# Layer norm statistics of two rows per bn_stats, and a selection matrix from one tensor_tensor, in a three-layer graph network kernel

## The chip, the cores and the metric

The kernel runs on one core of one Trainium2 chip. The metric is the device time of one launch in microseconds (us); lower is better. A core has five engines that run side by side and wait for each other only through semaphores. In the profile they are PE (TensorE, matrix products; PEld is its weight load), DVE (VectorE, elementwise work), ACT (ScalarE, activations), POOL (GpSimd, here only the issuer of indirect DMAs) and SP (SyncE, the issuer of the other DMAs).

## The reference, cut to what matters

A graph has 50,000 nodes with 128 float32 features each and 25,000 edges, sorted by destination. Two graph layers without edge features, a layer norm, one layer with edge features, and a layer norm follow each other:

```python
def gin(x, W1, b1, W2, b2):                    # stages A and B
    agg = segment_sum(x[src], dst, 50000)      # add each edge's source row to its destination
    return relu((x + agg) @ W1 + b1) @ W2 + b2
h = relu(gin(x, W1a, b1a, W2a, b2a))           # stage A
h = relu(gin(h, W1b, b1b, W2b, b2b))           # stage B
x = layernorm(x + h)                           # over the 128 features of a node
logits = x[src] @ Ws + bs + x[dst] @ Wd + bd + edge_attr @ Wa + ba     # stage C
msg = sigmoid(logits) * (x[src] @ Wm + bm)
agg = segment_sum(msg, dst, 50000)
y = x + silu(concat([x, agg]) @ W1 + b1) @ W2 + b2
out = layernorm(x + (layernorm(y) * gamma + beta))
```

The layer norms use the mean and the variance of 128 numbers, with 1e-5 added to the variance.

## The kernel before, in words

**Tiles.** The nodes are cut into 98 groups of 512. In SBUF a group is a tile of 128 partitions x 4 rows (`J = 4`) x 128 features: partition p holds nodes 4p to 4p+3. A group is cut into three spans of partitions (0 to 42, 43 to 85, 86 to 127; `SPANS`, `K = 3`), each with up to 128 edges that end in it.

**Edges.** POOL fetches the source rows of a span's 128 edges with one indirect DMA (`by_index`, L916), so a group has three gathers in stages A and B (`xsrc`), and six in stage C (`xsrc` and `xdst`). Which rows they fetch stands in `index`, which DVE copies out four groups ahead (`stage_index`, L394). POOL has no other work in the stages. The sum over edges is a matrix product with a selection matrix `sel` of 128 edges x 512 nodes: `sel[e, node]` is 1 where edge e ends in that node. DVE builds it with one comparison per span (`build`, L405): the constant `local_node` (172 numbers: 4 x 43) against one number per partition, `dst_local`, that says where this edge goes. `sel` has two buffers. In stages A and B it is built two groups ahead, in stage C one.

**Stages.** A, B and C each run through all groups before the next begins, since the next stage's gathers read rows that this one writes to DRAM (`h1`, `x1`). In a stage, every engine runs one step per group, in an order written out by hand, with work of several groups in one step: `group_at(r, u, lag)` is the group `lag` steps back, and the steps are unrolled over 8 groups (`BODY`) in a loop. After the last gather of a stage, the groups still in the pipeline are worked off (four to nine steps).

**Layer norm.** `row_stats` (L413) makes bn_stats of each of the group's four rows: from 128 numbers the instruction gives the count, the mean and the sum of squared deviations of the even and of the odd elements, apart. `moments` makes mean and variance of these six numbers, in five instructions in three parts (L427 to L429, L432, L435), for a pair of groups at once (8 columns in B; in C 16, of the two layer norms). `Scales` then makes 1/sqrt with 12 small instructions that each wait for the one before (the links, L458 to L468), and they are spread between DVE's larger instructions: behind each comparison of `sel`, between the four bn_stats, and so on. The last link makes the offset `off`. ACT applies the scale and the offset (L832). This work of a pair falls mainly in odd steps (u = 1, 3, 5, 7).

**DVE's step in C** (`step_c`): `hid` (L605, waits for ACT's sigmoid), `index`, the three comparisons, `norm*gamma` (L618), `y` (L623, waits for PE), `norm+beta` (L627), bn_stats of y, the second residual (L594), `msgT` (L601), bn_stats of the second residual.

Of the kernel before, what the change touches and what calls it, by code (L numbers as in the profile page):

```python
# [7 lines left out]
I32 = mybir.dt.int32  # L8
# [5 lines left out]
EPS = 1e-5  # L14
# [3 lines left out]
P = 128  # L18
# [6 lines left out]
SLOTS = 4  # L25
SPANS = [(0, 43), (43, 86), (86, P)]
K = len(SPANS)
WIDTH = J * 43
BLOCKS = -(-GROUPS * K // P)
ROW = 200  # L30
ROWS = E // ROW
# [40 lines left out]
def gnn_kernel(nc, t, out):  # L72

    ctx = ExitStack()
    with ctx:
        def sb(name, shape, dt=F32):
            return ctx.enter_context(nc.sbuf_tensor(name, shape, dt))
# [7 lines left out]
        def slot_sems(name, slots=SLOTS):  # L85
# [13 lines left out]
        o += BLOCKS  # L99
        ends_part = consts[:, o:o + BLOCKS]  # L100
        o += BLOCKS
        local_node = consts[:, o:o + WIDTH].rearrange("p (j q) -> p j q", j=J)
        o += WIDTH
        ident = consts[:, o:o + P]

# [60 lines left out]
        outt = [sb(f"outt{u}", [P, J, D]) for u in range(SLOTS)]  # L166
        index = [sb(f"index{u}", [P, 2, K], I32) for u in range(SLOTS)]
        src_idx, dst_idx = ([i[:, c, :] for i in index] for c in range(2))
        sel = [sb(f"sel{s}", [P, J, P]) for s in range(2)]
        hT = [sb(f"hT{s}", [P, J, P]) for s in range(2)]  # L170
        hid = [sb(f"hid{s}", [P, J, P]) for s in range(2)]

# [23 lines left out]

        PAIR = 2 * J
        LN = [{"stats": sb(f"stats{p}", [P, 2, PAIR, 6]), "rest": sb(f"rest{p}", [P, 2 * PAIR]), "half": sb(f"half{p}", [P, 2 * PAIR], I32),
               **{part: sb(f"{part}{p}", [P, 2 * PAIR]) for part in ("sum", "dif", "var", "rstd", "off")}} for p in range(2)]  # L200

        banks = [ctx.enter_context(nc.psum_tensor(f"bank{b}", [P, GROUP], F32)) for b in range(8)]

# [11 lines left out]
        def layer_sems(name, names):  # L215
            return {"name": name, **sems(name, names), "in": slot_sems(f"{name}_in", BODY),
                    "gathered": slot_sems(f"{name}_gathered"), "stored": slot_sems(f"{name}_stored")}

        GIN = "index built agg hT mm1 hid mm2 out"
        A = {**layer_sems("a", GIN + " y"), "x": x, "w1": weights["W1a"], "b1": bias["b1a"], "w2": weights["W2a"], "norm": False, "any": False, "no": 0}  # L220
        B = {**layer_sems("b", GIN + " y stats dif var chain"), "res": slot_sems("b_res", BODY),
             "x": h1, "w1": weights["W1b"], "b1": bias["b1b"], "w2": weights["W2b"], "b2": brow_bf["b2b"], "norm": True, "any": False, "no": 1}
        C = {**layer_sems("c", "index built edgeT srcT dstT attT logits gatemm gate msgT msgmm msg xT xTs sumT aggT w1 sig hid w2 y "
                          "stats dif var norm ga gb y2 stats2 chain out"),
             "att": slot_sems("c_att"), "res": slot_sems("c_res", BODY), "x": x1, "any": False, "no": 2}

        A_any, B_any, C_any = ({**L, "any": True} for L in (A, B, C))
# [14 lines left out]
        def number(r, u):  # L242
            return r * BODY + u
# [68 lines left out]
        def _(dve):  # L312
# [83 lines left out]
            def build(group, L, only=None):  # L396

                if group is None or L["any"]:
                    return
                r, u = group  # L400
                for k, (p0, p1) in enumerate(SPANS):
                    if only is not None and k != only:
                        continue
                    goes_to = dst_local[:, bass.ds(number(r, u) * K + k, 1)]
                    last = v.tensor_scalar(sel[u % 2][:, :, p0:p1], local_node[:, :, 0:p1 - p0], goes_to, None, ALU.is_equal)  # L405
                if only in (None, K - 1):
                    last.then_inc(L["built"], 1)

            def row_stats(values, slot, u, n, done, between=lambda: None):
                for j in range(J):  # L410
                    if j > 0:
                        between()
                    last = v.bn_stats(ln_of(u)["stats"][:, n, (u % 2) * J + j, :], values[:, slot, j, :])  # L413
                last.then_inc(done, 1)

            def moments(pair, no, L, cols, waits, parts=(0, 1, 2)):

                if pair is None:
                    return  # L420
                ln = ln_of(pair[1])
                st = ln["stats"][:].rearrange("p n c s -> p (n c) s")[:, 0:cols]
                total, dif, var = (ln[part][:, 0:cols] for part in ("sum", "dif", "var"))
                if 0 in parts:
                    for name, value in waits:
                        dve.wait_ge(L[name], value)
                    v.tensor_tensor(total, st[:, :, 1], st[:, :, 4], ALU.add)  # L427
                    v.tensor_tensor(dif, st[:, :, 1], st[:, :, 4], ALU.subtract)
                    v.scalar_tensor_tensor(var, st[:, :, 2], D * EPS, st[:, :, 5], ALU.add, ALU.add).then_inc(L["dif"], 1)  # L429
                if 1 in parts:  # L430
                    dve.wait_ge(L["dif"], no * 2 - 1)
                    v.scalar_tensor_tensor(dif, dif, 0.25, dif, ALU.mult, ALU.mult).then_inc(L["dif"], 1)  # L432
                if 2 in parts:
                    dve.wait_ge(L["dif"], no * 2)
                    v.scalar_tensor_tensor(var, var, 1.0 / D, dif, ALU.mult, ALU.add).then_inc(L["var"], 1)  # L435

            class Scales:

# [6 lines left out]
                def go(self, links=1):  # L445
                    if self.group is None:
                        return
                    ln = ln_of(self.group[1])
                    c = slice(0, self.cols)
                    for _ in range(links):  # L450
                        n, self.at = self.at, self.at + 1
                        if n == 0:
                            for name, value in self.var_done:
                                dve.wait_ge(self.L[name], value)
                        else:
                            dve.wait_ge(self.L["chain"], self.no * LINKS - (LINKS - n))
                        if n == 0:
                            ins = v.tensor_single_scalar(ln["half"][:, c], ln["var"][:, c].bitcast(I32), 1, ALU.logical_shift_right)  # L458
                        elif n == 1:
                            ins = v.tensor_scalar(ln["rstd"][:, c].bitcast(I32), ln["half"][:, c], -1.0, float(0x5F3759DF), ALU.mult, ALU.add)  # L460
                        elif n == LINKS - 1:
                            ins = v.scalar_tensor_tensor(ln["off"][:, c], ln["sum"][:, c], -0.5, ln["rstd"][:, c], ALU.mult, ALU.mult)  # L462
                        elif n % 3 == 2:
                            ins = v.tensor_tensor(ln["rest"][:, c], ln["rstd"][:, c], ln["rstd"][:, c], ALU.mult)
                        elif n % 3 == 0:
                            ins = v.scalar_tensor_tensor(ln["rest"][:, c], ln["rest"][:, c], -0.5, ln["var"][:, c], ALU.mult, ALU.mult)
                        else:
                            ins = v.scalar_tensor_tensor(ln["rstd"][:, c], ln["rest"][:, c], 1.5, ln["rstd"][:, c], ALU.add, ALU.mult)  # L468
                        ins.then_inc(self.L["chain"], 1)
# [55 lines left out]
            def gin(L):  # L525
                def step(r, u):
# [19 lines left out]

                        waits.append(("out", upto(*normed)))
                    scales = Scales(ended, pairs_upto(*ended) if ended else 0, L, PAIR, waits, at=0 if odd else FIRST_LINKS)
                    ended_now = ended if odd else None
                    if last := group_at(r, u, 3):  # L550
                        lr, lu = last
                        dve.wait_ge(L["res"][lu], 16 * (lr + 1))
                        dve.wait_ge(L["mm2"], upto(lr, lu))
                        v.scalar_tensor_tensor(ysum[:, lu], by_j(banks[4 + lu % SLOTS]), 0.0, xres[lu][:], ALU.max, ALU.add).then_inc(L["y"], 1)
                    pairs = pairs_upto(*ended_now) if ended_now else 0
                    moments(ended_now, pairs, L, PAIR, [], parts=(1,))
                    if not odd:
                        scales.go()
                    if now := group_at(r, u, 0):

                        dve.wait_ge(L["agg"], upto(*now))
                    stage_index(group_at(r, u, -SLOTS), L)
                    moments(ended_now, pairs, L, PAIR, [], parts=(2,))
# [10 lines left out]
                    if odd:  # L574
                        scales.go(FIRST_LINKS - scales.at)
                    else:
                        moments(last, 0, L, PAIR, [("stats", upto(*last))] if last else [], parts=(0,))
                run(dve, step, 0, 5 if L["norm"] else 3)

            def step_c(C, r, u):
# [24 lines left out]
                elif now and not C["any"]:  # L606

                    dve.wait_ge(C["gathered"][0], 16 * 2 * K)
                moments(either, no, C, 2 * PAIR, [], parts=(1,))
                stage_index(group_at(r, u, -SLOTS), C)  # L610
                moments(either, no, C, 2 * PAIR, [], parts=(2,))
                for k in range(K):
                    build(nxt, C, k)
                    scales.go()
# [27 lines left out]
                    row_stats(y2, ou, old[1], 1, C["stats2"])  # L642
                if not odd:
                    waits = [(name, upto(*group)) for name, group in (("stats", last), ("stats2", old)) if group]
                    moments(last or old, 0, C, 2 * PAIR, waits, parts=(0,))

            def layers(A, B, C):
                if A["any"]:
# [469 lines left out]
```

## Time and profile before

| what | value |
|---|---|
| timed runs, median (lowest to highest) | 1625.71 us (1624.77 to 1625.81, 3 runs) |
| profiled execution, span from first to last instruction | 1622.5 us |
| lies around the span (median less span) | 3.2 us |
| stage A, first to last gather issue | 50.6 to 420.8 us |
| stage B | 434.2 to 801.1 us |
| stage C | 824.2 to 1573.2 us |
| busy, share of the span | PE 87%, DVE 76%, POOL 71%, ACT 63% |

The profiled execution has no time of its own in the record beside its span; the difference of 3.2 us to the median of the runs is start and end of the launch. A busy share over the whole span mixes three stages with different limits, so each stage is read by itself. Issue of a DMA by POOL counts as busy here; waits and register work don't.

### The profile page before, as it was taken

What the parts mean: (1) busy time and instruction counts of PE and PEld (TensorE: products, weight loads), DVE (VectorE), ACT (ScalarE), POOL (GpSimd) and SP (SyncE); (2) the same over time, 40 slices, a digit from 0 to 9 for tenths busy, and PEclk for the clock granted to TensorE, in tenths of its full rate; (3) what the DMA queues carried; (4) which work ended last, traced back from release to release, by engine and by line L of the source; (5) the groups of instructions that cost most, each with busy time, mean ns of one, the idle gap of its engine ahead of it and who ended that gap; (6) DMA issues with size and microseconds to landing.
All of it is one profiled execution on the core that took longest, in us unless ns stands there. A gap on an engine that the chain in (4) does not pass through costs nothing.

```text
span 1622.5 us, 34620 instructions
## 1 busy us (share of the span) xinstructions
PE 1414.1 (87%) x8347; PEld 1122.5 (69%) x8347; DVE 1225.9 (76%) x5000; ACT 1017.6 (63%) x2256; POOL 1150.6 (71%) x1203
## 2 busy tenths in 40 slices
PE   0588888888689989999949999999999999999991
PEld 0477767777567777777737777777777778777771
DVE  5355555555378888878826889999989999899997
ACT  0133333333247777767745788888888888888886
POOL 4577777777577777777557777777777777777760
PEclk9999999999899999999979999999999999999996
DMA  3466666666478888888634455454554555544541
GB/s 74 130 195 194 188 189 193 188 192 184 145 246 263 260 266 258 266 257 273 195 117 123 114 151 147 142 153 141 146 143 143 152 140 149 148 142 142 156 138 59
DMA packets 183581, 279.81 MB, mean 172 GB/s; under 512 B 36075, under 2 KB 76590, under 8 KB 183534
## 3 DMA queue, kind: packets, MB, share of 16 engines
q1 hardware_dynamic: 145326, 200.94, 38.8%
q0 software_dynamic: 38208, 78.38, 18.4%
q8 instruction: 14, 0.23, 0.1%
q14 instruction: 33, 0.27, 0.1%
HBM read 202.10 MB, written 77.07 MB: 172 GB/s over the span
## 4 chain that ended last, share of the span: by engine, by line
PE 31%; POOL 26%; DMA 18%; issue 16%; DVE 7%; ACT 1%; DVEq 1%; POOLq 0%; SPq 0%; ACTq 0%
POOL xsrc L916 16%; POOL xdst L916 10%; DMA xsrc<-in_x,index 8%; PE bank L719 6%; DMA xsrc<-h,index 5%; PE bank L751 3%; DMA xdst<-x,index 2%; PE bank L722 2%; PE bank L767 2%; PE bank L795 2%; PE bank L786 2%; PE bank L727 2%; PE bank L778 2%; PE bank L738 2%; PE bank L783 2%
## 5 line engine op out<-in xcount | busy, mean ns | idle before, releaser
L916 POOL DMA_INDIRECT xsrc<-x,index x294 | 278.0, 945 | 111.4 <-issue 85.0
L916 POOL DMA_INDIRECT xdst<-x,index x294 | 293.0, 997 | 89.7 <-issue 81.2
L916 POOL DMA_INDIRECT xsrc<-in_x,index x294 | 281.8, 958 | 103.1 <-issue 67.0
L916 POOL DMA_INDIRECT xsrc<-h,index x294 | 278.5, 947 | 101.8 <-issue 79.9
L832 ACT ACTIVATE outt<-ysum,off,rstd 128x128 f32<-128x128 f32 x784 | 324.8, 502 | 13.2 <-DVE off L462 13.2
L719 PE MATMUL bank<-sel,xsrc 128*128 128x172 f32 (+1 forms) x1176 | 219.7, 323 | 101.7 <-DMA xsrc<-in_x,index 59.0
L413 DVE BATCH_NORM_STATS2 stats<-ysum 128x6 f32<-128x128 f32 x1176 | 277.3, 280 | 0.2
L719 PEld LDWEIGHTS bank<-sel,xsrc 128*128 128x128 f32 x1176 | 178.3, 192 | 126.5 <-issue 88.9
L405 DVE TENSOR_SCALAR sel<-consts,dst_local 128x172 f32<-128x172 f32 (+1 forms) x882 | 255.2, 320 | 0.2 <-issue 0.2
L846 ACT ACTIVATE hid<-bank,col_b1a 128x512 f32<-128x512 f32 x98 | 67.4, 688 | 261.6 <-PE bank L727 261.6
L530 DVE COPY hT<-bank 128x512 f32<-128x512 f32 x98 | 67.8, 692 | 176.6 <-PE bank L722 176.6
L832 ACT ACTIVATE norm<-ysum,off,rstd 128x128 f32<-128x128 f32 x392 | 160.3, 482 | 0.0
L846 ACT ACTIVATE hid<-bank,col_b1b 128x512 f32<-128x512 f32 x98 | 67.4, 687 | 113.0 <-PE bank L727 111.9
L738 PEld LDWEIGHTS bank<-W2a,hid 128*128 128x128 f32 x784 | 103.7, 193 | 47.0 <-issue 46.9
L738 PEld LDWEIGHTS bank<-W2b,hid 128*128 128x128 f32 x784 | 104.0, 193 | 35.3 <-issue 32.5
L795 PEld LDWEIGHTS bank<-sel,msg 128*128 128x128 f32 x588 | 95.4, 189 | 46.9 <-issue 46.9
L394 DVE COPY index<-edge_nodes 128x6 int32 (+1 forms) x300 | 63.5, 214 | 79.2 <-PE bank L722 68.1
L722 PE MATMUL bank<-consts,xin 128*128 128x128 f32 x784 | 119.5, 275 | 0.0
L895 ACT ACTIVATE gate<-bank,gate_bias 128x384 f32<-128x384 f32 x98 | 57.0, 581 | 94.3 <-PE bank L782 94.3
L767 PEld LDWEIGHTS bank<-W,hid 128*128 128x128 f32 x784 | 103.1, 192 | 3.9
L738 PE MATMUL bank<-W2a,hid 128*128 128x128 f32 x784 | 104.1, 276 | 0.0
L738 PE MATMUL bank<-W2b,hid 128*128 128x128 f32 x784 | 104.0, 276 | 0.0
(119 smaller groups left out, 3085.5 us busy)
## 6 DMA issues: line engine op xcount, KB each, us to landing
xin<-in_x SPq DMA_DIRECT2D x98, 256.0 KB, 3.3
h<-outt SPq DMA_DIRECT2D x98, 256.0 KB, 2.2
xin<-h SPq DMA_DIRECT2D x98, 256.0 KB, 3.2
xres<-in_x SPq DMA_DIRECT2D x98, 256.0 KB, 3.5
x<-outt SPq DMA_DIRECT2D x98, 256.0 KB
xin<-x SPq DMA_DIRECT2D x98, 256.0 KB, 2.8
out_dram<-outt SPq DMA_DIRECT2D x98, 256.0 KB, 3.0
xatt<-in_edge_attr SPq DMA_DIRECT2D x294, 64.0 KB
```

What stands on the lines that cost most here:

```text
L394: v.tensor_copy(index[u % SLOTS][:], edge_nodes[:, :, bass.ds(number(r, u) * K, K)]).then_inc(L["index"], 1)
L405: last = v.tensor_scalar(sel[u % 2][:, :, p0:p1], local_node[:, :, 0:p1 - p0], goes_to, None, ALU.is_equal)
L413: last = v.bn_stats(ln_of(u)["stats"][:, n, (u % 2) * J + j, :], values[:, slot, j, :])
L530: v.tensor_copy(hT[u % 2][:], by_j(banks[u % 2])).then_inc(L["hT"], 1)
L719: te.matmul(acc[:, :, p0:p1], xsrc[u % SLOTS][:, k, :], sel[u % 2][:, :, p0:p1], start=(k == 0), stop=False)
L722: last = te.matmul(acc[:, j, :], xin[u][:, j, :], ident, start=L["any"], stop=(L["any"] or j == J - 1), is_transpose=True)
L738: last = te.matmul(acc[:, j, :], hid[s][:, j, :], L["w2"][:], start=not L["norm"], stop=(not L["norm"] or j == J - 1))
L767: ins = te.matmul(acc[:, j, :], hid[0][:, j, :], weights["W2"][:], start=False, stop=(j == J - 1))
L795: ins = te.matmul(by_j(banks[6])[:, :, p0:p1], msg[:, k, :], sel[u % 2][:, :, p0:p1], start=False, stop=(k == K - 1))
L832: last = a.activation(into, value[:, j, :], ACT.Identity, bias=ln["off"][:, c:c + 1], scale=ln["rstd"][:, c:c + 1])
L846: a.activation(hid[s][:], by_j(banks[2 + s]), ACT.Relu, bias=L["b1"][:, 0:1]).then_inc(L["hid"], 1)
L916: g.indirect_dma_start(dest, None, rows, bass.IndirectOffsetOnAxis(ap=index, axis=0)).then_inc(done, 16)
```

## The change

There are two parts.

1. `row_stats` makes one bn_stats of two rows. Its input is the two rows interleaved (`"p e f -> p f e"`): first element of row one, first of row two, second of row one, and so on. "Even" and "odd" are then the two rows, and each triple of the result is a row's own count, mean and sum of squares. Four bn_stats of 128 elements become two of 256, `moments` becomes one tensor_scalar (`variance`), and the semaphore `dif` with its waits is gone. `off` is made from the mean in `stats`.
2. `build` makes the whole selection matrix with one tensor_tensor. Its inputs are `local_node`, repeated for the three spans, and the three numbers of `dst_local`, each repeated 172 times; both lie in SBUF. For this the third span is 43 wide too, and `sel` has 129 columns per row instead of 128 (the last is not read).

```diff
-        local_node = consts[:, o:o + WIDTH].rearrange("p (j q) -> p j q", j=J)
+        local_node = consts[:, o:o + WIDTH].rearrange("p (k j q) -> p k j q", k=1, j=J).to_broadcast([P, K, J, STEP])
...
-        sel = [sb(f"sel{s}", [P, J, P]) for s in range(2)]
+        sel = [sb(f"sel{s}", [P, J, K * STEP]) for s in range(2)]
...
-                for k, (p0, p1) in enumerate(SPANS):
-                    if only is not None and k != only:
-                        continue
-                    goes_to = dst_local[:, bass.ds(number(r, u) * K + k, 1)]
-                    last = v.tensor_scalar(sel[u % 2][:, :, p0:p1], local_node[:, :, 0:p1 - p0], goes_to, None, ALU.is_equal)
                 if only in (None, K - 1):
-                    last.then_inc(L["built"], 1)
+                    into = sel[u % 2][:].rearrange("p j (k q) -> p k j q", k=K)
+                    goes_to = dst_local[:, bass.ds(number(r, u) * K, K)].rearrange("p (k j q) -> p k j q", j=1, q=1).to_broadcast([P, K, J, STEP])
+                    v.tensor_tensor(into, local_node, goes_to, ALU.is_equal).then_inc(L["built"], 1)
 
             def row_stats(values, slot, u, n, done, between=lambda: None):
-                for j in range(J):
-                    if j > 0:
+                for h in range(J // 2):
+                    if h > 0:
                         between()
-                    last = v.bn_stats(ln_of(u)["stats"][:, n, (u % 2) * J + j, :], values[:, slot, j, :])
+                    two_rows = values[:, slot, 2 * h:2 * h + 2, :].rearrange("p e f -> p f e")
+                    last = v.bn_stats(ln_of(u)["stats"][:, n, (u % 2) * (J // 2) + h, :], two_rows)
                 last.then_inc(done, 1)
 
-            def moments(pair, no, L, cols, waits, parts=(0, 1, 2)):
+            def row_moments(ln, cols):
+                by_row = ln["stats"][:].rearrange("p n c (e s) -> p (n c e) s", s=3)
+                return by_row[:, 0:cols, 1], by_row[:, 0:cols, 2]
+
+            def variance(pair, L, cols, waits):
...
-                if 0 in parts:
-                    for name, value in waits:
-                        dve.wait_ge(L[name], value)
-                    v.tensor_tensor(total, st[:, :, 1], st[:, :, 4], ALU.add)
-                    v.tensor_tensor(dif, st[:, :, 1], st[:, :, 4], ALU.subtract)
-                    v.scalar_tensor_tensor(var, st[:, :, 2], D * EPS, st[:, :, 5], ALU.add, ALU.add).then_inc(L["dif"], 1)
-                if 1 in parts:
-                    dve.wait_ge(L["dif"], no * 2 - 1)
-                    v.scalar_tensor_tensor(dif, dif, 0.25, dif, ALU.mult, ALU.mult).then_inc(L["dif"], 1)
-                if 2 in parts:
-                    dve.wait_ge(L["dif"], no * 2)
-                    v.scalar_tensor_tensor(var, var, 1.0 / D, dif, ALU.mult, ALU.add).then_inc(L["var"], 1)
+                for name, value in waits:
+                    dve.wait_ge(L[name], value)
+                squares = row_moments(ln, cols)[1]
+                v.tensor_scalar(ln["var"][:, 0:cols], squares, 1.0 / D, EPS, ALU.mult, ALU.add).then_inc(L["var"], 1)
...
-                            ins = v.scalar_tensor_tensor(ln["off"][:, c], ln["sum"][:, c], -0.5, ln["rstd"][:, c], ALU.mult, ALU.mult)
+                            ins = v.scalar_tensor_tensor(ln["off"][:, c], row_moments(ln, self.cols)[0], -1.0, ln["rstd"][:, c], ALU.mult, ALU.mult)
```

DVE's order changes; the other engines run the same instructions. First place: DVE, stage C, inside the loop, an odd step from its `index` to `norm*gamma`. (`half`, `rstd`, `rest` are the links of `Scales`.) Before:

```order
L394 COPY index<-edge_nodes 128x6
L435 SCALAR_TENSOR_TENSOR var<-var,dif 128x16
L405 TENSOR_SCALAR sel<-consts,dst_local 128x4x43
L458 TENSOR_SCALAR half<-var 128x16
L460 TENSOR_SCALAR rstd<-half 128x16
L405 TENSOR_SCALAR sel<-consts,dst_local 128x4x42
L464 TENSOR_TENSOR rest<-rstd 128x16
L618 TENSOR_TENSOR norm<-norm,gamma 128x512
```

The rows of the sequencer alone, and the second of the two equal comparisons, which stands between `half` and `rstd`, are left out here. With the change:

```order
L395 COPY index<-edge_nodes 128x6
L451 TENSOR_SCALAR half<-var 128x16
L453 TENSOR_SCALAR rstd<-half 128x16
L405 TENSOR_TENSOR sel<-consts,dst_local 128x3x4x43
L457 TENSOR_TENSOR rest<-rstd 128x16
L605 TENSOR_TENSOR norm<-norm,gamma 128x512
```

The comparisons were one behind each of `var`, `half` and `rstd`; now the links `half` and `rstd` follow each other without anything between them, and one instruction of 516 elements stands where the third comparison stood. In an even step, which has no links, it stands straight behind `index` and straight ahead of `norm*gamma`.

Second place: DVE at the very end of the program, from the last bn_stats to the first links of the last pair. Before:

```order
L413 BN_STATS stats<-ysum 128x6 x4
L427 TENSOR_TENSOR sum<-stats 128x16
L428 TENSOR_TENSOR dif<-stats 128x16
L429 SCALAR_TENSOR_TENSOR var<-stats 128x16
L432 SCALAR_TENSOR_TENSOR dif<-dif 128x16
L435 SCALAR_TENSOR_TENSOR var<-var,dif 128x16
L458 TENSOR_SCALAR half<-var 128x16
L460 TENSOR_SCALAR rstd<-half 128x16
```

With the change:

```order
L412 BN_STATS stats<-ysum 128x6 x2
L428 TENSOR_SCALAR var<-stats 128x16
L451 TENSOR_SCALAR half<-var 128x16
L453 TENSOR_SCALAR rstd<-half 128x16
L457 TENSOR_TENSOR rest<-rstd 128x16
```

Two bn_stats and four small instructions are gone from this chain.

## Rows read from the trace of the kernel before

**Rows 1.** The page: busy us (share of the span) and instructions of each engine.
```profile
PE 1414.1 (87%) x8347; PEld 1122.5 (69%) x8347; DVE 1225.9 (76%) x5000; ACT 1017.6 (63%) x2256; POOL 1150.6 (71%) x1203
```

**Rows 2.** POOL's gathers by line, 60 to 1580 us: xcount | busy, mean ns | idle before.
```profile
L916 POOL DMA_INDIRECT xdst<-x,index x294 | 293.0, 997 | 89.7 <-issue 81.2 <-DVE index L394 8.5
L916 POOL DMA_INDIRECT xsrc<-h,index x294 | 278.5, 947 | 101.8 <-issue 79.9 <-DMA h<-outt 12.5 <-DVE index L394 9.4
L916 POOL DMA_INDIRECT xsrc<-x,index x294 | 278.0, 945 | 111.4 <-issue 85.0 <-DVE index L394 26.4
L916 POOL DMA_INDIRECT xsrc<-in_x,index x287 | 275.0, 958 | 87.4 <-issue 65.2 <-DVE index L394 22.2
```

**Rows 3.** Line L916, 60 to 1580 us: ns min/median/max, first and last start.
```profile
L916 POOL DMA_INDIRECT xsrc<-x,index x294: 940/944/1038, 824.2 to 1569.4; - x147
L916 POOL DMA_INDIRECT xdst<-x,index x294: 940/945/1403, 828.0 to 1573.2; - x147
```

**Rows 4.** POOL in order of time, 902 to 907 us (C): start, duration in us.
```profile
902.40 0.94 POOL L916 DMA_INDIRECT xsrc<-x,index  x1 [0.30 <-issue]
903.64 1.40 POOL L916 DMA_INDIRECT xdst<-x,index  x1 [0.30 <-issue]
905.35 1.31 POOL L916 DMA_INDIRECT xdst<-x,index  x1 [0.30 <-issue]
```

**Rows 5.** DVE in order of time, the same stretch.
```profile
902.07 0.75 DVE L605 SCALAR_TENSOR_TENSOR hid<-bank,col_b,sig 128x512 f32<-128x512 f32 x1 [0.17 <-ACT sig L872]
902.80 0.82 DVE L405 TENSOR_SCALAR sel<-consts,dst_local 128x172 f32<-128x172 f32 x3
903.54 0.68 DVE L618 TENSOR_TENSOR norm<-norm,gamma 128x512 f32<-128x512 f32 x1
905.15 0.68 DVE L627 TENSOR_TENSOR norm<-norm,beta 128x512 f32<-128x512 f32 x1
905.75 0.87 DVE L413 BATCH_NORM_STATS2 stats<-ysum 128x6 f32<-128x128 f32 x4
```

**Rows 6.** Busy time by stretch, C, 1000 to 1100 us: PE, PEld, DVE, ACT, POOL, PE clock.
```profile
1000.00:1100.00 100.00, 99.01 (x576) 77.77 (x575) 92.07 (x352) 84.66 (x198) 75.89 (x80) 1.00 0.50 146
```

**Rows 7.** DVE in order of time, C, two successive steps' first instruction.
```profile
1209.62 0.75 DVE L605 SCALAR_TENSOR_TENSOR hid<-bank,col_b,sig 128x512 f32<-128x512 f32 x1 [0.16 <-ACT sig L872]
...
1217.14 0.75 DVE L605 SCALAR_TENSOR_TENSOR hid<-bank,col_b,sig 128x512 f32<-128x512 f32 x1 [0.50 <-ACT sig L872]
```

**Rows 8.** Waits, all engines: us in total, times, longest.
```profile
PE bank L751 <- DMA xdst<-x,index: 33.7, 13, 22.3
```

**Rows 9.** DVE by line and shape, whole span: xcount | busy, mean ns | idle before.
```profile
L413 DVE BATCH_NORM_STATS2 stats<-ysum 128x6 f32<-128x128 f32 x1176 | 277.3, 280 | 0.2
L618 DVE TENSOR_TENSOR norm<-norm,gamma 128x512 f32<-128x512 f32 x98 | 66.6, 680 | 0.0
L464 DVE TENSOR_TENSOR rest<-rstd 128x16 f32<-128x16 f32 x153 | 25.1, 164 | 0.2
L464 DVE TENSOR_TENSOR rest<-rstd 128x8 f32<-128x8 f32 x147 | 22.8, 155 | 0.2
L427 DVE TENSOR_TENSOR sum<-stats 128x16 f32<-128x16 f32 x51 | 9.5, 186 | 5.0
L427 DVE TENSOR_TENSOR sum<-stats 128x8 f32<-128x8 f32 x49 | 8.7, 177 | 1.7
```

**Rows 10.** DVE in order of time, last steps of C, 1610 to 1615 us.
```profile
1612.54 0.87 DVE L413 BATCH_NORM_STATS2 stats<-ysum 128x6 f32<-128x128 f32 x4
1613.44 0.19 DVE L427 TENSOR_TENSOR sum<-stats 128x16 f32<-128x16 f32 x1
...
1614.27 0.17 DVE L458 TENSOR_SCALAR half<-var 128x16 int32<-128x16 int32 x1
```

**Rows 11.** Busy time by stretch, one of A and one of B; columns as in Rows 6.
```profile
200.00:300.00 100.00, 87.03 (x526) 70.21 (x527) 53.64 (x157) 31.63 (x53) 75.93 (x80) 1.00 0.63 189
600.00:700.00 100.00, 92.81 (x564) 74.01 (x563) 83.05 (x470) 72.12 (x161) 75.62 (x81) 0.98 0.84 264
```

More of the change, by code:

```diff
@@ L27 @@
 K = len(SPANS)
-WIDTH = J * 43
+STEP = 43
+WIDTH = J * STEP
 BLOCKS = -(-GROUPS * K // P)
@@ L198, in gnn_kernel @@
         PAIR = 2 * J
-        LN = [{"stats": sb(f"stats{p}", [P, 2, PAIR, 6]), "rest": sb(f"rest{p}", [P, 2 * PAIR]), "half": sb(f"half{p}", [P, 2 * PAIR], I32),
-               **{part: sb(f"{part}{p}", [P, 2 * PAIR]) for part in ("sum", "dif", "var", "rstd", "off")}} for p in range(2)]
+        LN = [{"stats": sb(f"stats{p}", [P, 2, PAIR // 2, 6]), "rest": sb(f"rest{p}", [P, 2 * PAIR]), "half": sb(f"half{p}", [P, 2 * PAIR], I32),
+               **{part: sb(f"{part}{p}", [P, 2 * PAIR]) for part in ("var", "rstd", "off")}} for p in range(2)]
         banks = [ctx.enter_context(nc.psum_tensor(f"bank{b}", [P, GROUP], F32)) for b in range(8)]
@@ L220, in gnn_kernel @@
         A = {**layer_sems("a", GIN + " y"), "x": x, "w1": weights["W1a"], "b1": bias["b1a"], "w2": weights["W2a"], "norm": False, "any": False, "no": 0}
-        B = {**layer_sems("b", GIN + " y stats dif var chain"), "res": slot_sems("b_res", BODY),
+        B = {**layer_sems("b", GIN + " y stats var chain"), "res": slot_sems("b_res", BODY),
              "x": h1, "w1": weights["W1b"], "b1": bias["b1b"], "w2": weights["W2b"], "b2": brow_bf["b2b"], "norm": True, "any": False, "no": 1}
         C = {**layer_sems("c", "index built edgeT srcT dstT attT logits gatemm gate msgT msgmm msg xT xTs sumT aggT w1 sig hid w2 y "
-                          "stats dif var norm ga gb y2 stats2 chain out"),
+                          "stats var norm ga gb y2 stats2 chain out"),
              "att": slot_sems("c_att"), "res": slot_sems("c_res", BODY), "x": x1, "any": False, "no": 2}
@@ L421, in moments @@
                 ln = ln_of(pair[1])
-                st = ln["stats"][:].rearrange("p n c s -> p (n c) s")[:, 0:cols]
-                total, dif, var = (ln[part][:, 0:cols] for part in ("sum", "dif", "var"))
-                if 0 in parts:
-                    for name, value in waits:
-                        dve.wait_ge(L[name], value)
-                    v.tensor_tensor(total, st[:, :, 1], st[:, :, 4], ALU.add)
-                    v.tensor_tensor(dif, st[:, :, 1], st[:, :, 4], ALU.subtract)
-                    v.scalar_tensor_tensor(var, st[:, :, 2], D * EPS, st[:, :, 5], ALU.add, ALU.add).then_inc(L["dif"], 1)
-                if 1 in parts:
-                    dve.wait_ge(L["dif"], no * 2 - 1)
-                    v.scalar_tensor_tensor(dif, dif, 0.25, dif, ALU.mult, ALU.mult).then_inc(L["dif"], 1)
-                if 2 in parts:
-                    dve.wait_ge(L["dif"], no * 2)
-                    v.scalar_tensor_tensor(var, var, 1.0 / D, dif, ALU.mult, ALU.add).then_inc(L["var"], 1)
+                for name, value in waits:
+                    dve.wait_ge(L[name], value)
+                squares = row_moments(ln, cols)[1]
+                v.tensor_scalar(ln["var"][:, 0:cols], squares, 1.0 / D, EPS, ALU.mult, ALU.add).then_inc(L["var"], 1)
             class Scales:
@@ L548, in step @@
                     scales = Scales(ended, pairs_upto(*ended) if ended else 0, L, PAIR, waits, at=0 if odd else FIRST_LINKS)
-                    ended_now = ended if odd else None
                     if last := group_at(r, u, 3):
@@ L554, in step @@
                         v.scalar_tensor_tensor(ysum[:, lu], by_j(banks[4 + lu % SLOTS]), 0.0, xres[lu][:], ALU.max, ALU.add).then_inc(L["y"], 1)
-                    pairs = pairs_upto(*ended_now) if ended_now else 0
-                    moments(ended_now, pairs, L, PAIR, [], parts=(1,))
                     if not odd:
@@ L562, in step @@
                     stage_index(group_at(r, u, -SLOTS), L)
-                    moments(ended_now, pairs, L, PAIR, [], parts=(2,))
                     nxt = group_at(r, u, -2)
@@ L576, in step @@
                     else:
-                        moments(last, 0, L, PAIR, [("stats", upto(*last))] if last else [], parts=(0,))
+                        variance(last, L, PAIR, [("stats", upto(*last))] if last else [])
                 run(dve, step, 0, 5 if L["norm"] else 3)
@@ L608, in step_c @@
                     dve.wait_ge(C["gathered"][0], 16 * 2 * K)
-                moments(either, no, C, 2 * PAIR, [], parts=(1,))
                 stage_index(group_at(r, u, -SLOTS), C)
-                moments(either, no, C, 2 * PAIR, [], parts=(2,))
                 for k in range(K):
@@ L644, in step_c @@
                     waits = [(name, upto(*group)) for name, group in (("stats", last), ("stats2", old)) if group]
-                    moments(last or old, 0, C, 2 * PAIR, waits, parts=(0,))
+                    variance(last or old, C, 2 * PAIR, waits)
             def layers(A, B, C):
```

## The prediction
> **What bounds the kernel now.** I read the busy shares first: PE 87%, DVE 76%, POOL 71% [rows 1]. No engine looks full, and DVE, which the change relieves, looks like a candidate. Next I read each engine by stage. The idle time ahead of POOL's gathers settles it: 87.4 us over 287 gathers in A and 89.7 over 294 in C are 0.305 us each, the same everywhere [rows 2]. The reader is to see that POOL never waits longer than this fixed 0.30; what is above it is the two stage changes (12.5 for `h` in B's row; 111.4 less 294 x 0.305, so 22, at the start of C). So POOL issues gather after gather, 0.944 + 0.305 = 1.249 us apart, through every stage. Three per group make 3.75 us in A and B, six make 7.49 in C. A needs 54% of DVE's time and B 83% [rows 11], and neither sets the pace there.
>
> In C there is a second bound. PE is 99% busy [rows 6], and two steps' first DVE instructions stand 1217.14 - 1209.62 = 7.52 us apart [rows 7], hardly more than POOL's 7.49. The stage itself runs at (1573.2 - 824.2) / 98 = 7.64 us per group [rows 3]. The difference is in the gathers' durations: most take 0.945, some up to 1.403 [rows 3], with a mean of 0.997 for `xdst` [rows 2], and PE then waits for their rows (33.7 us in 13 waits, of which 22.3 at the start) [rows 8].
>
> What stretches a gather stands side by side in time. `norm*gamma` starts at 903.54, a gather 0.10 behind it at 903.64, and this takes 1.40 instead of 0.94; `norm+beta` starts at 905.15, a gather at 905.35, and it takes 1.31 [rows 4, 5]. Both gathers were held until 0.56 to 0.57 us after the start of the DVE instruction (0.10 + 0.46; 0.20 + 0.37). Both instructions have two inputs in SBUF. The gather at 902.40 begins inside `hid` (902.07 to 902.82), of whose large inputs one is in PSUM, and takes its 0.94: it isn't held. So a tensor_tensor of 512 elements with both inputs in SBUF closes a window of 0.56 us in which no gather begins, and POOL, which has no slack, passes the delay on.
>
> **The change, part by part.**
>
> *Build, on DVE.* Three comparisons take 0.74 us in a row when nothing stretches them; here they run from 902.80 to the next start at 903.54 [rows 5]. The new instruction has 516 elements; its nearest rows are `norm*gamma`, 680 ns for 512 [rows 9], and `norm+beta` of the same size, behind which the next starts after 905.75 - 905.15 = 0.60 us [rows 5]. So DVE saves about 0.1 us per group. This is hidden: DVE has idle time in all stages.
>
> *Build, on POOL.* The new instruction is of the kind that holds gathers: both inputs are in SBUF. If its start falls evenly over the gathers' 1.249 us, a gather begins in its 0.56 us with a chance of 0.45 and is held 0.28 us in the mean: 0.125 us per build, 12.3 us per stage of 98 groups. The comparisons hold gathers now too, but less: against 0.944, the A gathers are stretched by 14 ns in the mean, 4.1 us in 294; the B ones by 3 ns, 0.9 us [rows 2]. So A becomes 8 us longer and B 11. Bounds: from below, the window holds nothing and today's cost goes too (-4 and -1); from above, the start falls always early in the window (0.5 us each, 49 us per stage). I take the even spread, as the builds follow the landing of a gather's rows, whose delay varies.
>
> In C an even spread of today's three such instructions (L618, L627, L594) would cost 3 x 12.3 = 37 us, with nothing for the comparisons. The rows say (0.997 - 0.944) x 294 = 15.6, plus 0.3 for `xsrc`: 43% of it [rows 2]. PE's 7.52 and POOL's 7.49 are so close that the gathers drift slowly against DVE, and stay long at places where they aren't held. Four windows at the same share cost 0.43 x 49 = 21, 5 more than now. Bounds: at best C runs at PE's 7.52, (7.64 - 7.52) x 98 = 12 less; at worst four evenly spread windows, 49 - 16 = 33 more.
>
> *bn_stats.* No row shows one of 256 elements. One of 128 takes 280 ns; four in a row take 0.87 us from the first start to the last end [rows 5], so the next can start after (0.87 - 0.28) / 3 = 0.195. Elements cost (680 - 280) / 384 = 1.04 ns [rows 9], so one of 256 should block 0.195 + 0.133 = 0.33, and two 0.66 instead of 0.78: 0.12 us saved per group and norm. From above: the input now jumps from row to row, 512 bytes at each element, and if each element cost twice its 1.04 ns, an instruction would block 0.60, and a pair 0.41 more than four now. The nearest rows with a stride are L427, which reads every sixth number: 177 ns for 8 columns and 186 for 16, 9 ns more, and L464 without stride 155 and 164, 9 ns more as well [rows 9]. A stride costs a fixed 22 ns there, and nothing per element, so I take 0.33.
>
> *Variance.* Five small instructions become one. Between other work that is about 4 x 0.09 us of DVE per pair, hidden in the stages. But links that stood behind a comparison or a bn_stats now follow each other directly and wait for each other, which gives part of it back in the steps with links; hidden too.
>
> *Where DVE isn't hidden.* After a stage's last gather nothing but the pipeline itself sets the end. In the last steps of C DVE works without a gap: from `sum` at 1613.44 to the first link at 1614.27 are 0.83 us [rows 10], and with one instruction and one wait this becomes about 0.20. Three pairs stand there in full and one in half: 3 x 0.63 + 0.4 = 2.3 us. Seven times four bn_stats save 0.12 each: 0.8. The same at the end of B, with one pair and links that now stand bare, saves about 0.4. A's end has no layer norm: nothing. Together -3.5 us.
>
> **Sum.** A +8, B +11, C +5, ends -3.5: +20.5 us on the profiled span of 1622.5, which gives 1643; with the 3.2 us around it, and so on the median of the runs (1625.7), **1646 us**, 1.3% slower. Without the C term, which is the least sure, it would be 1641. No other queue changes: SP's loads wait for DVE's `y` and PE as before, and no step is moved past a DMA.
>
> **The rivals.**
>
> *No hold (faster).* The new tensor_tensor doesn't stop the gathers, because its second input is three numbers repeated, or the hold in rows 4 and 5 has another cause. Then the comparisons' own holds go (A -4, B -1), C gets nearer to PE's 7.52 (-5 to -12), and the ends give -3.5: -14 to -20, 1608. It decides as soon as a build in A leaves gathers at 0.945. For it: no instruction of the trace has such an input; against it: three different lines with two SBUF inputs hold gathers and one with a PSUM input doesn't [rows 4, 5]. 
>
> *Gathers find the gaps.* The delayed gathers shift POOL against DVE until they begin between the windows: in A and B half of the even spread (+2, +5), in C PE's pace (-12), ends -3.5: -8, 1617. For it: today's C, with 43% of the even spread; against it: in A the landing of the rows moves by more than 0.1 us from group to group. If it holds in C only half, it is near no change. 0.13.
>
> *bn_stats at half rate (slower still).* Each element costs twice. A and B still hide it: B's DVE share goes from 83% to about 90%. In C DVE is 92% busy [rows 6], 7.05 us per group; two norms add 0.83, less 0.25 from the rest, gives 7.6, above POOL and PE, and with its waits 7.8 to 8.1: C +15 to +45. The ends gain nothing. With A +8 and B +11 this is +34 to +64, about 1675. The Trainium skill speaks for it: in "Advanced Engine Details and Errata", section SBUF Cachelines, a different 16-byte line at each access is penalized, and two accesses per line are needed to hide the latency; here every access changes the line. The rows L427 and L464 above, at 24 bytes of stride, show no such penalty per element. 0.08.
>
> **Chances and range.** The forecast 0.67, and its own range is 1632 to 1664 (C from -5 to +15, A and B between half and one and a quarter of the even spread). No hold 0.12, gaps 0.13, half rate 0.08. For 8 in 10 the range reaches down to 1616, which takes in more than half of the gaps case and leaves out no hold, and up to 1670, which leaves out most of half rate: about 0.2 outside. A difference of 0.2% (3 us) is about what a measurement of this kernel can tell from none. Faster: no hold 0.12 and most of the gaps, 0.07 of its 0.13: 0.19. Same: 0.05. Slower: 0.76.
>
> **What would show it.** In the profile after, each step has its row: A's and B's gathers with a mean of about 0.986 us (0.944 + 12.3 / 294) instead of 0.958 and 0.947, and an idle time of still 0.305 each; single gathers of up to 1.4 us that begin just behind a build; in C a mean of about 0.98 over both gathers; bn_stats of 256 at about 410 ns; 0.2 us from the last `var` to the first link; about 46 us instead of 49.3 from the last gather's start to the end of the span. It is wrong if the gathers of A stay at 0.945 (no hold), if bn_stats takes 540 ns or more (half rate), or if POOL's idle time grows, which would mean that DVE is late with `index`.

## The result: 2.9% slower, and the profile after

The changed kernel takes 1672.12 us (median of 4 runs, 1670.56 to 1674.62) against 1625.76 us; the ratio is 1.0286 with a 95% interval of 1.0271 to 1.0300. The direction was forecast, and that the new build holds gathers; the size was not: 1646 was forecast, in a range up to 1670. The span of the profiled execution grew by 50.0 us, from 1622.5 to 1672.5.

POOL's gathers by line in the changed kernel, from 60 to 1650 us, in the columns of [rows 2]:

```profile
L903 POOL DMA_INDIRECT xdst<-x,index x294 | 308.8, 1050 | 89.6 <-issue 88.7 <-DVE index L395 0.9
L903 POOL DMA_INDIRECT xsrc<-x,index x294 | 299.3, 1018 | 111.0 <-issue 74.7 <-DVE index L395 36.4
L903 POOL DMA_INDIRECT xsrc<-h,index x294 | 290.9, 989 | 102.1 <-issue 76.5 <-DVE index L395 12.8 <-DMA h<-outt 12.7
L903 POOL DMA_INDIRECT xsrc<-in_x,index x287 | 277.6, 967 | 87.5 <-issue 67.6 <-DVE index L395 19.8
```

The idle time ahead of a gather is what it was (89.6 us over 294, 0.305 each), so POOL waits no longer than before and still sets the pace. All four means are longer: 967, 989, 1018 and 1050 ns instead of 958, 947, 945 and 997. First and last start of the same gathers (minimum, median and maximum in ns ahead of them) give each stage's length:

```profile
L903 POOL DMA_INDIRECT xsrc<-h,index x294: 940/945/1425, 437.2 to 816.4; - x147
L903 POOL DMA_INDIRECT xsrc<-x,index x294: 938/945/1452, 839.1 to 1621.0; - x147
L903 POOL DMA_INDIRECT xdst<-x,index x294: 940/947/1550, 842.9 to 1625.2; - x147
L903 POOL DMA_INDIRECT xsrc<-in_x,index x287: 940/945/1427, 59.7 to 423.5; - x144
```

From its first to its last gather, A takes 373.1 us instead of 370.1 (it began at 50.5, before at 50.6), B 379.2 instead of 366.9, C 786.0 instead of 749.0. From the last gather to the end of the span are 47.3 us instead of 49.3, between B and C 22.7 instead of 23.1, and the rest is within 0.3. So 3.0 + 12.3 + 37.0 - 2.0 - 0.4 is the 50 us, and three quarters of it lie in C. It is the gathers themselves that take longer: by their means, 294 x (1018 - 945 + 1050 - 997) ns make 37.0 us in C.

POOL in order of time in C, two steps and the two behind them:

```profile
1193.18 0.94 POOL L903 DMA_INDIRECT xsrc<-x,index  x1 [0.30 <-issue]
1194.43 1.13 POOL L903 DMA_INDIRECT xdst<-x,index  x1 [0.30 <-issue]
1195.86 1.42 POOL L903 DMA_INDIRECT xdst<-x,index  x1 [0.30 <-issue]
...
1201.35 1.42 POOL L903 DMA_INDIRECT xsrc<-x,index  x1 [0.30 <-DVE index L395]
1203.07 0.94 POOL L903 DMA_INDIRECT xdst<-x,index  x1 [0.30 <-issue]
...
1210.55 1.02 POOL L903 DMA_INDIRECT xdst<-x,index  x1 [0.30 <-issue]
1211.88 1.43 POOL L903 DMA_INDIRECT xdst<-x,index  x1 [0.31 <-issue]
...
1217.38 1.41 POOL L903 DMA_INDIRECT xsrc<-x,index  x1 [0.30 <-DVE index L395]
```

DVE in the same stretches; all these have two inputs in SBUF:

```profile
1193.46 0.68 DVE L405 TENSOR_TENSOR sel<-consts,dst_local 128x516 f32<-128x516 f32 x1
1194.06 0.67 DVE L605 TENSOR_TENSOR norm<-norm,gamma 128x512 f32<-128x512 f32 x1
...
1195.78 0.68 DVE L614 TENSOR_TENSOR norm<-norm,beta 128x512 f32<-128x512 f32 x1
...
1201.25 0.70 DVE L405 TENSOR_TENSOR sel<-consts,dst_local 128x516 f32<-128x516 f32 x1
...
1210.08 0.68 DVE L605 TENSOR_TENSOR norm<-norm,gamma 128x512 f32<-128x512 f32 x1
...
1211.81 0.68 DVE L614 TENSOR_TENSOR norm<-norm,beta 128x512 f32<-128x512 f32 x1
...
1217.28 0.69 DVE L405 TENSOR_TENSOR sel<-consts,dst_local 128x516 f32<-128x516 f32 x1
```

Each stretched gather begins 0.07 to 0.47 us behind one of these and is held until 0.56 us behind that one's start, to within a few hundredths, as in [rows 4, 5]. The gathers of 0.94 us began outside of them. What matters is the repetition: the gathers at 1195.86 and 1211.88, and those at 1201.35 and 1217.38, are the same two of the twelve of two steps, and they are held by the same instruction at the same distance, 16.0 us later again. Counted over all of C, three of the twelve places carry 50 of the 53 us by which gathers were stretched, and at two of them the gather is held by more than 0.1 us in 44 and 45 of the 49 pairs of steps. Before, the stretch in C was 16 us; two of the places carried 12 of it, but each in 12 of the 49 pairs only.

### The profile page after: what moved, and what is told of

It is laid out like the page before. It is cut to its first block, busy times and chain, and to the rows that moved or that the text cites. A ratio compares the mean times of both kernels' runs of the same rounds, so it can differ in the third digit from the quotient of the medians.

```text
span 1672.5 us, 32515 instructions
## 1 busy us (share of the span) xinstructions
PE 1423.8 (85%) x8347; PEld 1123.5 (67%) x8347; DVE 1161.1 (69%) x3424; ACT 1021.1 (61%) x2256; POOL 1203.1 (72%) x1203
## 4 chain that ended last, share of the span: by engine, by line
PE 35%; POOL 21%; DMA 21%; issue 14%; DVE 5%; ACT 2%; DVEq 1%; POOLq 0%; ACTq 0%; SPq 0%
POOL xsrc L903 13%; DMA xsrc<-in_x,index 9%; POOL xdst L903 8%; PE bank L706 6%; DMA xsrc<-h,index 6%; DMA xdst<-x,index 5%; PE bank L738 3%; PE bank L754 3%; PE bank L709 3%; PE bank L782 2%; PE bank L773 2%; PE bank L714 2%; PE bank L765 2%; PE bank L770 2%; PE bank L769 2%
## 5 line engine op out<-in xcount | busy, mean ns | idle before, releaser
L903 POOL DMA_INDIRECT xsrc<-x,index x294 | 299.3, 1018 | 111.0 <-issue 74.7
L903 POOL DMA_INDIRECT xdst<-x,index x294 | 308.8, 1050 | 89.6 <-issue 88.7
L903 POOL DMA_INDIRECT xsrc<-h,index x294 | 290.9, 989 | 102.1 <-issue 76.5
L412 DVE BATCH_NORM_STATS2 stats<-ysum 128x6 f32<-128x256 f32 x588 | 229.6, 420 | 0.2
L405 DVE TENSOR_TENSOR sel<-consts,dst_local 128x516 f32<-128x516 f32 x294 | 203.6, 693 | 0.0
L610 DVE TENSOR_TENSOR ysum<-bank,xin 128x512 f32<-128x512 f32 x98 | 67.8, 692 | 75.3 <-PE bank L754 71.7
L738 PE MATMUL bank<-consts,xsrc 128*128 128x128 f32 x294 | 51.2, 283 | 62.7 <-DMA xdst<-x,index 62.2
```

The lines of the kernel that those rows point to most:

```text
L405: v.tensor_tensor(into, local_node, goes_to, ALU.is_equal).then_inc(L["built"], 1)
L412: last = v.bn_stats(ln_of(u)["stats"][:, n, (u % 2) * (J // 2) + h, :], two_rows)
L738: ins = te.transpose(by_k(banks[b])[:, k, :], rows[s][:, k, :], ident)
L903: g.indirect_dma_start(dest, None, rows, bass.IndirectOffsetOnAxis(ap=index, axis=0)).then_inc(done, 16)
```

## Experiments

Eight kernels were run, each beside the kernel before on the same chip (1627.1 us in both sets). "Stretch" is what the gathers of a stage take over 944 ns, added up from the trace of the profiled execution. The kernel before has 4.5 us of it in A, 1.2 in B and 16.3 in C; the changed one 7.4, 13.5 and 53.4.

**1. The new statistics alone.** The change with its second part undone.

```diff
+                    last = v.tensor_scalar(sel[u % 2][:, :, p0:p1], local_node[:, :, 0:p1 - p0], goes_to, None, ALU.is_equal)
...
-                    v.tensor_tensor(into, local_node, goes_to, ALU.is_equal).then_inc(L["built"], 1)
```

> The change with its second part undone: sel is built by three comparisons again, bn_stats and variance stay new. Theory (the build's tensor_tensor holds the gathers): the gathers' stretch falls back to about 4 us in A, 1 in B and 10 to 20 in C, and the shorter ends stay: 1618 to 1627 us. Rival (the shorter statistics move DVE's steps in C so that gathers are held more, whatever builds sel): C's stretch stays above 35 us, 1645 us or more.

Measured: 1618.73 us, ratio 0.9954 (0.9937 to 0.9970). POOL's gathers by line:

```profile
L906 POOL DMA_INDIRECT xdst<-x,index x294 | 288.7, 982 | 89.6 <-issue 82.9 <-DVE index L395 6.7
L906 POOL DMA_INDIRECT xsrc<-x,index x294 | 278.6, 948 | 111.1 <-issue 86.0 <-DVE index L395 25.1
L906 POOL DMA_INDIRECT xsrc<-h,index x294 | 278.4, 947 | 101.9 <-issue 78.4 <-DMA h<-outt 12.5 <-DVE index L395 11.0
```

B is back at 947 ns, C at a stretch of 12.8 us, and the shorter end stays (47.3 us). The first part of the change is by itself a gain of half a per cent; the loss needs the second. The rival falls: the statistics alone do not lengthen C, they shorten it by 3.6 us.

**2. The new build alone.** The kernel before, with the one tensor_tensor and the old statistics.

```diff
-                    last = v.tensor_scalar(sel[u % 2][:, :, p0:p1], local_node[:, :, 0:p1 - p0], goes_to, None, ALU.is_equal)
...
+                    v.tensor_tensor(into, local_node, goes_to, ALU.is_equal).then_inc(L["built"], 1)
```

> The kernel before with the second part alone: one tensor_tensor builds sel, statistics as before. Theory: A +3 to +8, B +9 to +14, C +25 to +45, ends unchanged: 1663 to 1690 us. Rival (statistics move C's steps): C within 15 us of before, 1640 to 1652 us.

Measured: 1664.84 us, ratio 1.0228 (1.0211 to 1.0245).

```profile
L914 POOL DMA_INDIRECT xdst<-x,index x294 | 317.0, 1078 | 89.6 <-issue 80.8 <-DVE index L395 8.8
L914 POOL DMA_INDIRECT xsrc<-h,index x294 | 288.5, 981 | 101.8 <-issue 75.6 <-DVE index L395 13.7 <-DMA h<-outt 12.5
L914 POOL DMA_INDIRECT xsrc<-x,index x294 | 280.2, 953 | 112.0 <-issue 79.5 <-DVE index L395 32.5
```

A +3.4, B +10.0, C +26.1 us: as expected. Two things were not. When each stretched gather of C is set beside the DVE instruction that it began in, the build accounts for 1.3 of the 42 us only, and `norm*gamma` and `norm+beta` for 36, against 10.4 before. So in this kernel the added window costs little by being met; the gathers fall at other places, and there they meet the windows that were there before. In the change itself it is otherwise: of its 53.4 us the build holds 22.4, `norm+beta` 20.8 and `norm*gamma` 8.9.

And the two parts don't add up: -8.4 us in experiment 1 and +37.7 here make +29.4, and the change costs +46.4. The difference is mainly in C, where -3.6 and +26.1 stand against +37.0: what the build costs there depends on what else is in the step.

**3. The build of C with one input from PSUM.** Same elements, order and length; the constant is copied to a free PSUM bank ahead of C.

```diff
-                    v.tensor_tensor(into, local_node, goes_to, ALU.is_equal).then_inc(L["built"], 1)
+                    nodes = local_psum.rearrange("p (k j q) -> p k j q", k=1, j=J).to_broadcast([P, K, J, STEP]) if L["no"] == 2 else local_node
+                    v.tensor_tensor(into, nodes, goes_to, ALU.is_equal).then_inc(L["built"], 1)
...
+                v.tensor_copy(local_psum, local_flat).then_inc(c_const, 1)
```

> The change, but in stage C the build reads its constant from a copy in PSUM, so that of its two large inputs only one is in SBUF; same elements, same order. Theory (two inputs in SBUF hold a gather): no gather of C is held by a build, C loses at least the build's 22 us: 1630 to 1652 us, A and B unchanged. Rival (any DVE instruction of this length or any shift of the steps holds the gathers as much): within 5 us of 1672.

Measured: 1637.04 us, ratio 1.0061 (1.0044 to 1.0077). DVE's builds by shape (A and B, then C), xcount | busy, mean ns | idle before:

```profile
L412 DVE TENSOR_TENSOR sel<-consts,dst_local 128x516 f32<-128x516 f32 x196 | 135.6, 693 | 0.0
L412 DVE TENSOR_TENSOR sel<-bank,dst_local 128x516 f32<-128x516 f32 x98 | 67.7, 691 | 0.0
```

The instruction takes as long, 691 ns, and not one gather of C is held by it: 71 began in its first 0.56 us, and none of them took more than 0.02 us over 0.944. C's stretch falls to 14.0 us and C to 746.5 us, while A and B stay about as in the changed kernel (+2.5 and +10.6 over before). So it is neither the length nor the place of the instruction that holds a gather, it is the second input in SBUF. With the build's own 22.4 us goes most of what `norm+beta` and `norm*gamma` held, 10.3 us instead of 29.7, though both are unchanged.

**4. The build of C behind `y`.** Both inputs in SBUF, the same instruction, another place in the step.

```diff
                 for k in range(K):
-                    build(nxt, C, k)
                     scales.go()
...
                     v.tensor_tensor(y[:, lu % SLOTS], by_j(banks[7]), xin[lu][:], ALU.add).then_inc(C["y"], 1)
+                build(nxt, C)
```

> The change, but in stage C the build stands behind y instead of behind index; same instructions. Theory (in C gathers and DVE move in step, so the sum hangs on where the windows stand in the step): C's stretch of 53 us moves by more than 10 us, up or down: below 1662 or above 1682 us. Rival (each window is met at an even spread, whatever its place): C's stretch 43 to 58 us, 1664 to 1680 us.

Measured: 1625.55 us (10 runs, 1620.44 to 1631.75), ratio 0.9999 (0.9986 to 1.0013). The profiled run is the fastest of the ten, 4.8 us below their middle, so the stretch read from it is on the low side.

```profile
L903 POOL DMA_INDIRECT xdst<-x,index x294 | 281.6, 958 | 89.6 <-issue 89.6
L903 POOL DMA_INDIRECT xsrc<-x,index x294 | 277.9, 945 | 111.3 <-issue 87.5 <-DVE index L395 23.8
```

C's stretch is 4.9 us instead of 53.4, less than before the change, and C takes 737.5 us. A and B still lose 2.5 and 8.7. The four windows are all there, but the gathers miss them: 84 begin in the first 0.56 us of such an instruction, where 192 do in the change, and they begin near its end and are held 0.05 us each instead of 0.28. An even spread, 49 us, is refuted for C.

**5. A third place, behind the bn_stats of `y`.**

```diff
-                    build(nxt, C, k)
...
                     row_stats(y, lu % SLOTS, lu, 0, C["stats"], scales.go)
+                build(nxt, C)
```

> The change, but in stage C the build stands behind the bn_stats of y, a third place. Theory (gathers and DVE move in step, the place of the windows in the step decides): C's stretch differs from an even spread's 49 us by more than 10 us, and the first place's 53 isn't repeated: C 737 to 770 us, 1618 to 1655 us. Rival (the place behind index was special only in holding gathers at an even spread, and the place behind y an exception): C's stretch 43 to 58 us, 1664 to 1680 us.

Measured: 1623.33 us (10 runs, 1619.98 to 1625.92), ratio 0.9976 (0.9967 to 0.9986).

```profile
L903 POOL DMA_INDIRECT xdst<-x,index x294 | 282.8, 962 | 89.7 <-issue 89.7
L903 POOL DMA_INDIRECT xsrc<-x,index x294 | 278.1, 946 | 111.3 <-issue 86.9 <-DVE index L395 24.4
```

C's stretch is 6.3 us and C 738.9 us. Two places of three leave the gathers alone; the one in the change, against `norm*gamma`, is the bad one.

**6. Comparisons in A and B, the late build in C.** With the new statistics.

```diff
-                if only in (None, K - 1):
+                if L["no"] < 2:
...
+                        last = v.tensor_scalar(sel[u % 2][:, :, p0:p1], local_rows[:, :, 0:p1 - p0], goes_to, None, ALU.is_equal)
...
+                elif only in (None, K - 1):
...
-                    build(nxt, C, k)
...
+                build(nxt, C)
```

> New statistics; three comparisons in A and B, one tensor_tensor from SBUF behind y in C. Theory: stage times add up: A and B as with the comparisons (11 us less than in the run with the late build), C as there, 737 to 745 us: 1606 to 1618 us. Rival (A and B set C's phase): C goes back above 760 us, 1635 us or more.

Measured: 1615.42 us, ratio 0.9933 (0.9917 to 0.9950). A 370.3, B 367.0, C 739.3 us: the stages add up.

**7. Comparisons everywhere, gamma and beta of C from PSUM.** With the new statistics.

```diff
-                    v.tensor_tensor(norm1[:, ou], norm1[:, ou], gamma[:], ALU.mult).then_inc(C["ga"], 1)
+                    v.tensor_tensor(norm1[:, ou], norm1[:, ou], gamma[:] if C["any"] else gamma_psum.to_broadcast([P, J, D]), ALU.mult).then_inc(C["ga"], 1)
...
+                    v.tensor_tensor(norm1[:, ou], norm1[:, ou], beta[:] if C["any"] else beta_psum.to_broadcast([P, J, D]), ALU.add).then_inc(C["gb"], 1)
```

> New statistics and three comparisons everywhere; gamma and beta of C from PSUM. Theory: what is left in C are the comparisons' short holds, 4 to 8 us, and the second residual's; C 738 to 744 us: 1608 to 1616 us. Rival as in the run before: 1617 us or more.

Measured: 1609.27 us, ratio 0.9893 (0.9876 to 0.9909). C's stretch is 2.6 us, and C 735.2 us, a little below what was expected.

**8. The same, with C's build as one tensor_tensor from PSUM.** This has the lowest median, though its runs overlap those of experiment 7.

```diff
+                    nodes = local_psum.rearrange("p (k j q) -> p k j q", k=1, j=J).to_broadcast([P, K, J, STEP])
+                    v.tensor_tensor(into, nodes, goes_to, ALU.is_equal).then_inc(L["built"], 1)
...
+                    v.tensor_tensor(norm1[:, ou], norm1[:, ou], gamma[:] if C["any"] else gamma_psum.to_broadcast([P, J, D]), ALU.mult).then_inc(C["ga"], 1)
```

> New statistics; sel by three comparisons in A and B, by one tensor_tensor from PSUM in C; gamma and beta of C are read from PSUM too, so that in C only the second residual has two inputs in SBUF. Theory: A and B hold as before (4 and 1 us), C's stretch is below 5 us and C runs at PE's pace, 736 to 740 us from its first to its last gather: 1606 to 1614 us. Rival (C has another source of stretch, such as the statistics): C's stretch stays above 10 us, 1617 us or more.

Measured: 1608.27 us, ratio 0.9888 (0.9871 to 0.9904). POOL's gathers of C, and the busy time of PE, PEld, DVE, ACT and POOL in the stretch of [rows 6]:

```profile
L924 POOL DMA_INDIRECT xsrc<-x,index x294 | 279.0, 949 | 111.5 <-issue 88.7 <-DVE index L402 22.8
L924 POOL DMA_INDIRECT xdst<-x,index x294 | 277.6, 944 | 89.6 <-issue 67.3 <-DVE index L402 22.3
```

```profile
1000.00:1100.00 100.00, 100.00 (x591) 79.22 (x589) 87.82 (x251) 85.82 (x202) 75.62 (x81) 1.00 0.51 147
```

C's stretch is 2.0 us, and C takes 734.5 us, 7.49 per group, which is POOL's own pace of six gathers. It is 1.1% faster than the kernel before and 3.8% faster than the change.

## Why the prediction was right about the hold and wrong about its sum in C

*What bounds the kernel.* Held: POOL's pace with its 0.305 us between gathers, and the hold by instructions with two inputs in SBUF. Experiment 3 shows that cause by itself. What failed is how the holds of C add up.

*A and B.* +8 and +11 were forecast, +3.0 and +12.3 measured. In B the even spread is right; in A 41 gathers were held by a build, near the 44 of an even spread (0.45 of 98), but they began late in it and were held 0.17 us each (7.1 us in all) instead of 0.28. Why A differs was not tried.

*C: the step that failed.* The prediction put it so: "Four windows at the same share cost 0.43 x 49 = 21, 5 more than now", and had 33 more as its worst case. It came to +37.0. The share of 43% belongs to the kernel before. There the start of every second `hid` shows PE's own pace, 15.03 us for two steps, in 34 of 48 pairs of steps; twelve gathers need 14.99, so they drift past DVE's windows, are held, and drift again for several pairs, as the prediction said. With the change this state is gone: 2 of the 48 pairs are that short, and the median is 16.13 us. PE's waits for `xdst`, 33.7 us in 13 times before [rows 8], in the changed kernel:

```profile
PE bank L738 <- DMA xdst<-x,index: 62.2, 46, 22.1
```

And in experiment 4, where the gathers miss the windows and 44 of the 48 pairs take 15.03 us again:

```profile
PE bank L738 <- DMA xdst<-x,index: 23.6, 4, 22.0
```

In the changed kernel PE is 94% busy in the stretch of [rows 6], not 99%:

```profile
1000.00:1100.00 100.00, 93.84 (x540) 72.93 (x539) 80.54 (x226) 79.62 (x185) 77.66 (x74) 1.00 0.46 137
```

The reading is this: a held gather lands late, PE and then DVE wait for it, and so DVE's windows move by as much as the gathers do. Their distance stays, and the same gathers are held in nearly every pair of steps. That the whole sum hangs on where the windows stand in the step is shown by experiments 4 and 5 (53 us of stretch at one place, 5 and 6 at two others), and that the build's own hits needn't carry it by experiment 2. Here an even spread was neither an estimate nor a bound. That the loop closes through PE's waits is read from these rows; no run opened it, so this part of the cause is not shown.

*bn_stats.* Forecast about 410 ns, blocking 0.33 us; measured 420 ns, and 0.75 us for two in a row:

```profile
L412 DVE BATCH_NORM_STATS2 stats<-ysum 128x6 f32<-128x256 f32 x588 | 229.6, 420 | 0.2
```

So the rival of half rate falls: reading two rows 512 bytes apart in turn costs nothing extra per element (140 ns for 128 more of them, 1.09 each). The Trainium skill ("Advanced Engine Details and Errata", section SBUF Cachelines) states a performance penalty where each access falls on a different line of 16 bytes. Here each access does, and no penalty shows: 420 ns, where twice the cost per element would have made about 680 (410 + 256 x 1.04). The measurement decides.

*The ends.* Forecast -3.5, measured -2.4. DVE in order of time at the end of C, to be set beside [rows 10]:

```profile
1663.34 0.76 DVE L412 BATCH_NORM_STATS2 stats<-ysum 128x6 f32<-128x256 f32 x2
1664.14 0.17 DVE L428 TENSOR_SCALAR var<-stats 128x16 f32<-128x16 f32 x1
1664.35 0.17 DVE L451 TENSOR_SCALAR half<-var 128x16 int32<-128x16 int32 x1
```

From `var` to the first link are 0.21 us instead of 0.83 from `sum` on, as forecast. The end of B gave its 0.4 us; the end of C gave 2.0 of the 3.1 forecast, and why was not tried. Around the span the profiled execution had 2.1 us (1674.62 less 1672.5), not the 3.2 of the forecast, which was a median of other runs less that span.

*The other rivals.* "No hold" fell with the first rows: a repeated second input holds like any other. (Against it the prediction counted three lines that hold gathers in [rows 4, 5]; those rows show two. The third, L594, does hold gathers in that trace, 17 of them by 1.9 us in all.) "Gathers find the gaps" did not happen in the change, but it is what experiments 4 and 5 show for another place of the same instruction.

## What to carry to other kernels

Where GpSimd issues gathers without a pause, look at every VectorE instruction with two inputs in SBUF: its cost is what it does to the gathers that begin in it, not what it takes on VectorE, and one input in PSUM takes that cost away at the same length. Saving instructions on an engine that isn't the bound brings little: here 2.4 us at the ends of the stages and 3.6 us in C, where fewer gathers were held (experiment 1). Merging small ones that hold briefly into one that holds long can cost many times that. When two engines run at nearly the same pace, a delay needn't add up from averages: find out which gathers are met, and try another place in the step.

## What the runs showed of the hardware that was not expected

Whether a gather is held is decided by the moment at which it begins. In C of the changed kernel 140 gathers were under way when a DVE instruction with two large inputs in SBUF began, and none of them took more than 0.01 us over 0.944. The one at 1193.18 was 0.28 us old when the build at 1193.46 began: it took its usual 0.94 us, and the build, directly behind the copy of `index`, its usual 0.68, so neither engine delayed the other. The hold stands in the profile as a longer gather, not as a wait for a semaphore. The three comparisons, with one large input and one number per partition, hold as well, but less: before the change 56 gathers of A that began in one by 0.08 us each. The second surprise is how much hangs on the place: moving one instruction by about 2 us within a step of 7.5 us (from 1.0 to 3.1 us behind the start of `hid`) was worth 47 us of 1672, with no instruction added or removed (experiment 4 against the change).
